# Last layer's end in a graph network: three terms of each row summed by TensorE in accumulators instead of by VectorE

**Trace summary.** The page is one execution under the profiler, slowest core; times in us unless marked ns, Lnnn a source line. Parts: engine busy times, 40 slices in busy tenths (PEclk is TensorE's granted clock), DMA queues, the critical chain, the costliest instruction groups (busy, mean ns, idle before and its releaser), DMA issues.

```text
span 7494.0 us, 104400 instructions
## 1 busy us (share of the span) xinstructions
PE 6181.1 (82%) x25864; PEld 3805.1 (51%) x25864; DVE 4797.9 (64%) x16201; ACT 2436.5 (33%) x7538; POOL 5052.1 (67%) x5286
## 2 busy tenths in 40 slices
PE   8998888889888888888887766667888887999991
PEld 4555555544355555444444444444555555777770
DVE  7986555655455555444444555554677777999998
ACT  3651111122111211011111222221232225888886
POOL 4767777730377777677776777777777775777760
PEclk9999989899899999899999887886999998999995
DMA  1004333334455555455555777775333335777772
GB/s 60 3 26 131 105 105 105 105 97 146 140 157 158 157 158 158 124 159 157 157 159 168 243 242 241 242 244 161 111 111 111 112 111 171 237 238 235 237 226 72
DMA packets 558309, 1139.29 MB, mean 152 GB/s; under 512 B 111608, under 2 KB 304093, under 8 KB 557599
## 3 DMA queue, kind: packets, MB, share of 16 engines
q0 software_dynamic: 248160, 657.14, 31.1%
q1 hardware_dynamic: 195886, 366.27, 13.7%
q10 hardware_dynamic: 113680, 109.21, 4.3%
HBM read 819.94 MB, written 312.26 MB: 151 GB/s over the span
## 4 chain that ended last, share of the span: by engine, by line
PE 37%; POOL 19%; DVE 15%; issue 14%; DMA 11%; ACT 2%; DVEq 1%; ACTq 0%; SPq 0%; POOLq 0%
POOL g L744 19%; PE ps L1138 14%; DMA g<-rel_d,edges 9%; PE ps L1343 5%; PE ps L1373 3%; PE ps L1564 3%; PE ps L1550 2%; DVE edges L1702 2%; DMA g<-rows_d,edges 2%; DVE AY L1839 1%; DVE AY L2119 1%; PE ps L1539 1%; DVE g L1693 1%; DVE AY L2112 1%; PE ps L1534 1%
## 5 line engine op out<-in xcount | busy, mean ns | idle before, releaser
L744 POOL DMA_INDIRECT g<-rel_d,edges x2487 | 2359.1, 949 | 1188.7 <-issue 636.9
L1839 DVE TENSOR_TENSOR AY<-AY,ps 128x256 f32 (+1 forms) x4160 | 1739.1, 418 | 2216.0 <-PE ps L1138 2198.8
L1138 PE MATMUL ps<-g,rows 128*128 128x256 f32 (+1 forms) x4160 | 1374.4, 429 | 653.8 <-DMA g<-rel_d,edges 224.6
L1138 PE MATMUL ps<-g,oh 128*128 128x256 f32 (+1 forms) x4160 | 1442.1, 451 | 270.1 <-DVE rows L1822 102.8
L1138 PEld LDWEIGHTS ps<-g,rows 128*128 128x128 f32 x4160 | 714.9, 202 | 1245.0 <-issue 523.2
L1138 PEld LDWEIGHTS ps<-g,oh 128*128 128x128 f32 x4160 | 792.5, 217 | 722.2 <-issue 373.7
L744 POOL DMA_INDIRECT g<-rows_d,edges x829 | 794.4, 958 | 264.0 <-issue 218.2
L744 POOL DMA_INDIRECT g<-in_x,edges x829 | 791.6, 955 | 264.8 <-issue 187.0
L1373 PE MATMUL ps<-AY,turned 128*128 128x512 f32 x1568 | 748.3, 601 | 0.9 <-ACT turned L771 0.9
L771 ACT ACTIVATE wt<-ps 128x512 f32<-128x512 f32 (+1 forms) x448 | 250.1, 559 | 1424.3 <-PE ps L1373 1392.6
L1822 DVE TENSOR_SCALAR rows<-col,edges 128x128 f32<-128x128 f32 x2080 | 622.7, 300 | 33.7 <-issue 25.5
(11 more groups left out here) (385 smaller groups left out, 9430.0 us busy)
## 6 DMA issues: line engine op xcount, KB each, us to landing
rel_d<-wt ACTq DMA_DIRECT2D x392, 256.0 KB, 2.4
turned_d<-AY SPq DMA_DIRECT2D x104, 512.0 KB, 4.1
wt<-turned_d SPq DMA_DIRECT2D x104, 512.0 KB
AY<-marks_d SPq DMA_DIRECT2D x104, 512.0 KB
rel_d<-g SPq DMA_DIRECT2D x49, 1024.0 KB, 4.4
g<-rel_d,edges POOLq DMA_INDIRECT x2487, 2.8
marks_d<-oh SPq DMA_DIRECT2D x104, 256.0 KB
marks_d<-rows SPq DMA_DIRECT2D x104, 256.0 KB
```

Of the source, the lines that this page charges most:

```text
L744: pool.indirect_dma_start(out=g[:, j, 0:width], out_offset=None, in_=table, in_offset=bass.IndirectOffsetOnAxis(ap=edges[:, word, c:c + 1] ...
L1138: ins = pe.matmul(sum_slot(order, j), one_hot_at(j % OHS), g[:, j, 0:width], start=True, stop=True)
L1839: dve.tensor_tensor(tile_at(A, t, width), tile_at(A, t, width), sum_slot(order, j), ALU.add)\
```

**Starting point.**

| | us |
|---|---|
| median of 3 runs | 7500.38 (7499.54 to 7502.2) |
| the profiled execution | 7495.91 |
| its span | 7494.0 |
| busy over the span: TensorE | 6181.1 (82%) |
| busy over the span: VectorE | 4797.9 (64%) |
| busy over the span: ScalarE | 2436.5 (33%) |
| busy over the span: GpSimd | 5052.1 (67%) |
| mean granted TensorE clock | 0.926 |
| end of the last edge chunk's addition, from the span's start | 7332.5 |

**Task.**

```python
h = (x @ W).reshape(n, H, F)                    # H = 4, F = 64
# softmax over the incoming edges of a node and its own loop
out = segment_sum(h[src] * alpha[..., None], dst).reshape(n, H * F) + bias
y = out + x
mu = mean(y); var = mean((y - mu) ** 2)
y = relu((y - mu) / sqrt(var + 1e-05) * ln_gamma + ln_beta)
x = layernorm(x + y)                            # the kernel's output
```

**Patch.** TensorE sums three terms of each tile in an accumulator: the weighed sums over edges, the weighed own rows and the residual, each as an fp32 matmul with the identity. The statistics (VectorE) and the first scale and shift (ScalarE) read the accumulators, which lie in two sets of four PSUM banks that the batches use in turn. VectorE keeps the weighing of the own rows, which it does one batch ahead. TensorE also does bf16 matmuls on constants whose results are overwritten: 72 behind the last edge chunk and 24 ahead of each later batch. To have enough semaphores, the one for the padding of `X` is merged with another.

```diff
+        def total_at(b, j):
+            return ps[:, 4 * (b % 2) + j // 2, j % 2 * D:(j % 2 + 1) * D]
+
...
-            sp.wait_ge(s_x_pad, 1)
+            sp.wait_ge(s_blank, 2)
...
-            pool.memset(X[:, NT - 1, :], 0.0).then_inc(s_x_pad, 1)
+            pool.memset(X[:, NT - 1, :], 0.0).then_inc(s_blank, 1)
...
# ScalarE
-                    applied(0, i, own[i], lambda j: A[:, TU * i + j, 0:D]).then_inc(s_hat, 1)
+                    applied(0, i, own[i], lambda j: total_at(i, j)).then_inc(s_hat, 1)
...
# TensorE
+            def kept_busy(b, n):
+                for k in range(n):
+                    pe.matmul(ps[:, 4 * (b % 2) + k % 4, 0:2 * P], big_ident[:, :], ident[:, :].bitcast(BF16), start=True,
+                              stop=True, skip_group_check=True)
+
+            pe.wait_ge(s_add3, NCH)
+            kept_busy(0, 72)
+            for b in range(TI):
+                if b > 1:
+                    pe.wait_ge(s_hat, b - 1)
+                if b:
+                    kept_busy(b, 24)
+                pe.wait_ge(s_weighed_own, b + 1)
+                pe.wait_ge(s_share, b + 1)
+                for j in range(TU):
+                    t = TU * b + j
+                    for k, v in enumerate((A[:, t, 0:D], own[b][:, j, :], X[:, t, :])):
+                        ins = pe.matmul(total_at(b, j), ident[:, :], v, start=(k == 0), stop=(k == 2))
+                ins.then_inc(s_total, 1)
...
# VectorE
+            def weigh_own(b):
+                own_h = own[b].rearrange("p t (h f) -> p t h f", h=H)
+                dve.wait_ge(s_own_in[own_part(b)], 16 * sum(own_part(n) == own_part(b) for n in range(TI)))
+                dve.tensor_tensor(own_h, own_h, by_head(batch(ex_l, b)), ALU.mult).then_inc(s_weighed_own, 1)
+
             for i in range(TI + 1):
                 if i < TI:
-                    a, x = batch(A2, i), batch(X, i)
-                    own_h = own[i].rearrange("p t (h f) -> p t h f", h=H)
-                    dve.wait_ge(s_own_in[own_part(i)], 16 * sum(own_part(b) == own_part(i) for b in range(TI)))
-                    link(dve.tensor_tensor(own_h, own_h, by_head(batch(ex_l, i)), ALU.mult))
-                    dve.wait_ge(s_share, i + 1)
-                    link(dve.tensor_tensor(a, a, own[i], ALU.add))
-                    link(dve.tensor_tensor(a, a, x, ALU.add))
-                    first = spread_of(0, i, lambda j: A[:, TU * i + j, 0:D])
+                    if i == 0:
+                        weigh_own(0)
+                    dve.wait_ge(s_total, i + 1)
+                    first = spread_of(0, i, lambda j: total_at(i, j))
                 if i:
                     x, y = batch(X, i - 1), own[i - 1]
                     dve.wait_ge(s_hat, i)
                     link(dve.tensor_tensor(y, y, over_batch(gamma3), ALU.mult))
                     link(dve.tensor_tensor(y, y, over_batch(beta3), ALU.add))
+                if i + 1 < TI:
+                    weigh_own(i + 1)
                 if i < TI:
                     scaled_by(0, i, first)
```

More of the change, by code:

```diff
@@ L371, in program @@
         s_edge_pad = sem("s_edge_pad")
-        s_x_pad = sem("s_x_pad")
         s_x_in = sem("s_x_in")
@@ L438, in program @@
         s_share = sem("s_share")
+        s_weighed_own = sem("s_weighed_own")
+        s_total = sem("s_total")
         s_mv = sem("s_mv")
```

**Effect.** New time over old: 1.0020, so close to no change.

The changed kernel takes 7515.12 us, median of 16 runs (7509.36 to 7518.98), against 7499.9 us for the kernel before (16 runs, 7496.15 to 7504.73): ratio 1.0020, 95% interval 1.0014 to 1.0027. It is 15 us slower.

What follows compares the result with a forecast made beforehand. VectorE sets the pace after the last edge chunk, at 20.05 us a batch, with ScalarE's loop next at 17.3. Five steady intervals -13, first batch +4, first interval +1: -8 us, so 7492 us, range 7485 to 7504.

Steps and rivals of the forecast that it cites:

- the first batch and the first interval: After the last edge chunk: first batch loses 4 us, TensorE needing about 8 against VectorE's 4.1; first interval grows 1 us.
- the price of a matmul: TensorE's sums in each batch: 0.29 us per fp32 matmul at full clock, so 21 take 6.2 us.
- The clock: TensorE, idle some 8 us before each batch's sums, starts them at half clock and recovers; sums take about 8 us.
- The strongest way to the other side: TensorE's clock stays half through all 21 matmuls: a batch takes 21 us, +19 us together, 7519 us; slower given 0.06.
- The few tenths a batch: VectorE's statistics, read from PSUM after the change, may cost a few tenths of a us more per batch.
- ScalarE's loop: Steady batches: second scaling, shares, root and VectorE's steps close in about 17.3 us, limiting the gain to 2.75 us a batch.

**Why the prediction was wrong.**

The forecast was 7492 us with a range of 7485 to 7504, and most likely no change over 0.2%; measured were 7515.12 us against 7499.9, slower by 0.20% with an interval of 0.14 to 0.27%.

**The main cause.** The change put a chain on VectorE's path that is longer than the work it took away. TensorE's sums begin only when the own rows are weighed, 9.57 us into a batch; they take 10.7 to 10.8 us, and 0.2 us later the statistics begin. That is 20.5 us a batch, more than the 20.03 us of the kernel before, in which VectorE did two adds, 4.1 us, for the same purpose. In the first batch and the first interval, where less or no work of VectorE hides the sums, 6.96 and 4.33 us were lost. Of the 10.8 us, 9.17 are the 21 fp32 matmuls of 256 columns at full clock, the rest is the half clock at their start. VectorE spared 28.8 us of adds and waited 47.9 us for TensorE instead, against 4.8 us for ScalarE before.

**The step that failed: the price of a matmul.** The forecast read a timeline entry "x2, 0.67 us" as two matmuls and took 0.29 us for each, 6.2 us for 21. The entry is one matmul: an fp32 matmul stands in the trace as two records. In a row these come every 0.215 us, so a matmul costs 0.43 us and 21 of them 9.17 us, half as much again as forecast. The changed kernel shows it in its counts, 7 x 21 = 147 matmuls as 294 records:

```profile
L1605 PE MATMUL ps<-AY,ident x168: 379/379/797, 7353.4 to 7480.5; 128*128 128x256 f32 x168
L1605 PE MATMUL ps<-X,ident x98: 379/379/634, 7354.3 to 7481.4; 128*128 128x256 f32 x98
L1605 PE MATMUL ps<-g,ident x28: 379/379/634, 7451.4 to 7481.0; 128*128 128x256 f32 x28
```

The page before had it too. It lists 4160 records of the chunk sums on `g,rows` and another 4160 on `g,oh`, but 4160 additions of their results on VectorE, and the code adds each result once:

```profile
L1839 DVE TENSOR_TENSOR AY<-AY,ps 128x256 f32 (+1 forms) x4160 | 1739.1, 418 | 2216.0 <-PE ps L1138 2198.8
L1138 PE MATMUL ps<-g,rows 128*128 128x256 f32 (+1 forms) x4160 | 1374.4, 429 | 653.8 <-DMA g<-rel_d,edges 224.6
L1138 PE MATMUL ps<-g,oh 128*128 128x256 f32 (+1 forms) x4160 | 1442.1, 451 | 270.1 <-DVE rows L1822 102.8
```

With the residual left out, so that a batch has 14 matmuls in place of 21, the first sums took 7.80 us in place of 10.83: 3.03 us for seven, 0.433 us each. The last stretch of that kernel took 158.1 us against 175.2 with the change and 161.5 before. Over seven batches the mis-sized price is about 7 x 3.0 = 21 us (an estimate), most of the 23 us between 7492 and 7515. The Trainium skill, in "FP8 and Floating Point Precision", section "TensorE Precision Notes", says that true fp32 goes through the array in four passes. An estimate from that, taking one column a cycle at 2.4 GHz, is 4 x 256 / 2.4 = 427 ns; by that rule, this case's trace agrees, with 0.43 us.

**The clock: right in kind and nearly in size.** The forecast expected half clock at the start of each batch's sums and a return within them, at a cost of 1.8 us. Measured: the steady sums take 10.7 to 10.8 us (20.52 us less 9.78) against 9.17 at full clock, 1.5 to 1.6 us more. The rows show the clock falling to 0.50 before the sums and back at 1.00 some 3.3 us into them. "TensorE: Matmul & The Clock Gate" of the Trainium skill, section "What's actually happening", has the same two levels, 1.2 GHz after idle and 2.4 GHz after busy time; the trace agrees (0.50 and 1.00). TensorE was idle for 7.0 us before the sums, not 8, and at half clock a matmul took 0.85 us where the forecast had about 0.55 (11.5 us for 21). With the idle time filled with constants the clock was at 1.00 throughout and the last stretch fell from 175.2 to 165.6 us, so the half clock made 9.6 of the 13.7 us lost there. But it stood in the forecast, and it is not why no gain came: at full clock the stretch was still longer than the 161.5 us of before (kernel time 7504.63 against 7502.18, ratio 0.9995 to 1.0014). Without any constants the steady intervals were 20.6 us, so the constants of the change did little.

**The strongest way to the other side: the number came near, by luck.** The forecast put 7519 us on a clock that stays at half through all 21 matmuls. The time was 7515, but the clock did come back; matmuls of 0.43 in place of 0.29 us made the sums that long. Had the clock stayed at half, 21 matmuls of 0.85 us would have taken 18 us a batch (an estimate), not the 11.5 us behind the 7519.

**The first batch and the first interval: too small.** The forecast gave 4 and 1 us for them; they lost 6.96 and 4.33 us. VectorE has nothing to do beside the sums of batch 0, which took 10.83 us plus 0.2 where the adds had taken 4.1. The first interval has neither gamma nor beta in it, so its 5.46 us of weighing and statistics are followed by all of the 9.17 us, 14.83 in place of 10.50 us. Both follow from the price. With 9.17 in place of 6.2 us the forecast's own terms give, as an estimate, 9.17 + 1.8 - 4.1 = 6.9 for the first batch, 5.46 + 9.17 - 10.5 = 4.1 for the first interval and 5 x (9.45 + 9.17 + 1.8 - 20.05) = 1.9 for the rest: +13 us in place of -8. The few tenths a batch that the forecast allowed for statistics read from accumulators were 0.04 us (2.42 against 2.38).

**ScalarE's loop as the bound: did not come to act.** The forecast held that second scaling, shares and root close in 17.3 us and set the interval, against 20.05 us before (its two rows are 20.03 apart). In the change the chain with the sums, 20.5 us, set it. With the own rows weighed ahead of gamma and beta the steady intervals went up and down between 15.9 and 22.1 us with a mean of 18.46. So 17.3 us is not a floor for a single interval, and the mean was above it, because in three of the five batches the sums waited for the shares: second scaling, shares and sums then follow each other.

**What stays open.** The traces explain 13.75 us of the 15.2 us between the medians. The rest is within what single executions of one kernel differ by, and no run tells whether it lies before the last edge chunk.

**What to carry to other kernels.**

Work moved from the engine that sets the pace to an idle one gains only if the new chain, from the moment its inputs are there, is shorter than the slack: here 9.57 us to the inputs plus 10.8 us of sums stood against a batch of 20.03 us. Work that nothing hides, as in the first batch here, costs its full length. Price a matmul by the spacing of several in a row and by the count of its results, not by one entry of a timeline, since an fp32 matmul filled two records in these traces. An fp32 sum of a 128 x 256 tile with the identity took 0.43 us a term on TensorE, where VectorE's add took 0.29 (2.06 us for seven tiles), so TensorE would pay here only where its sums are off the path.

**What was not expected of the hardware.**

Equal idle times did not give equal clocks. In the kernel with the own rows weighed first, TensorE was idle 2.87 us ahead of the sums of batch 1 and 2.88 us ahead of those of batch 2, with 24 constants before each. The clock fell within the first sums and stayed up within the second. Windows of that kernel, two of each, columns as above:

```profile
7366.00:7368.00 2.00, 2.00 (x7) 1.60 (x6) 0.00 (x0) 2.00 (x6) 0.00 (x0) 0.58 0.00 0
7368.00:7370.00 2.00, 2.00 (x6) 1.60 (x6) 0.00 (x0) 2.00 (x8) 0.00 (x0) 0.57 0.00 0
...
7382.00:7384.00 2.00, 2.00 (x10) 1.75 (x10) 1.97 (x2) 0.00 (x0) 0.00 (x0) 1.00 0.00 0
7384.00:7386.00 2.00, 2.00 (x11) 1.76 (x10) 1.93 (x3) 0.00 (x0) 0.00 (x0) 1.00 0.04 8
```

The sums took 10.86 us in the first case (7365.22 to 7376.08) and 9.17 in the second. The same stands between kernels: ahead of the sums of batch 1 TensorE was idle 2.88 us in the changed kernel, where the clock stayed at 1.00, and 2.87 us in the one with two terms, where it fell to 0.50 within the sums. What decides it these runs do not show.
